# Rotary attention of a four-layer model: the causal mask of the row scores goes in on TensorE, VectorE takes plain maxima of two heads at once

**Trace summary.** The page is one execution under the profiler, slowest core; times in us unless marked ns, Lnnn a source line. Parts: engine busy times, 40 slices in busy tenths (PEclk is TensorE's granted clock), DMA queues, the critical chain, the costliest instruction groups (busy, mean ns, idle before and its releaser), DMA issues. The chain is left out here.

```text
span 6032.4 us, 97232 instructions
## 1 busy us (share of the span) xinstructions
PE 4713.6 (78%) x37160; PEld 2735.5 (45%) x37160; DVE 3697.0 (61%) x11081; ACT 1851.2 (31%) x2829; POOL 2161.3 (36%) x2704
## 2 busy tenths in 40 slices
PE   5979797979797979595877868778687786877772
PEld 3444445444444444363443544535435444354442
DVE  3646464646464646364768567686686766857765
ACT  2333343334333334242323224132331322412320
POOL 1323232323232222444525236153361443614525
PEclk9989898989898989797888888888888888888886
DMA  4000000000000000372000000000000000000000
GB/s 146 6 18 6 18 6 18 6 18 6 18 6 18 6 18 6 112 232 74 4 15 13 8 20 4 15 14 6 18 6 12 18 5 17 8 9 20 3 15 5
DMA packets 141914, 146.71 MB, mean 24 GB/s; under 512 B 31256, under 2 KB 126042, under 8 KB 141042
## 3 DMA queue, kind: packets, MB, share of 16 engines
q1 hardware_dynamic: 114274, 93.48, 5.3%
q0 software_dynamic: 18432, 37.79, 2.2%
q10 hardware_dynamic: 8736, 8.91, 0.5%
HBM read 69.64 MB, written 62.59 MB: 22 GB/s over the span
## 5 line engine op out<-in xcount | busy, mean ns | idle before, releaser
L792 DVE CUSTOM_DVE_ANT_0 twin<-twin,w_mask_row 128x512 f32<-128x512 f32 (+3 forms) x2048 | 951.0, 521 | 329.7 <-PE twin L1761 328.3
L1761 PE MATMUL twin<-arena 32*128 32x128 f32 (+3 forms) x4096 | 799.4, 517 | 39.6 <-DMA arena<-hres 16.8
L1779 PE MATMUL twin<-arena 32*128 32x128 f32 (+3 forms) x4096 | 784.2, 499 | 35.3 <-DVE arena L792 33.9
L1707 PE MATMUL twin<-w_ident_b 128*128 128x512 bf16 x1536 | 454.9, 450 | 383.7 <-DVE mv L752 157.9
L1435 ACT ACTIVATE arena<-twin 128x768 f32<-128x768 f32 (+1 forms) x544 | 479.3, 881 | 691.6 <-PE twin L1790 387.5
L1779 PEld LDWEIGHTS twin<-arena 32*128 32x128 f32 x4096 | 342.8, 195 | 471.7 <-issue 283.3
L695 POOL TENSOR_SCALAR ve<-mv 128x4 f32<-128x4 f32 x128 | 27.7, 216 | 1467.8 <-DVE mv L752 1467.2
L321 POOL DMA_INDIRECT got<-sorted_y,back x288 | 281.1, 976 | 539.6 <-ACT ring L1641 289.0
L1707 PEld LDWEIGHTS twin<-w_ident_b 128*128 128x128 bf16 x1536 | 157.7, 112 | 651.5 <-DVE mv L752 180.6
L313 POOL DMA_INDIRECT sorted_x<-got,w_mo_first_slots x288 | 282.4, 981 | 467.5 <-DVE ring L866 302.2
L1761 PEld LDWEIGHTS twin<-arena 32*128 32x128 f32 x4096 | 353.6, 204 | 196.8 <-issue 109.2
(11 more groups left out here) (440 smaller groups left out, 10008.1 us busy)
## 6 DMA issues: line engine op xcount, KB each, us to landing
sorted_y<-arena SPq DMA_DIRECT2D x96, 256.0 KB, 2.8
sorted_x<-zeros ACTq DMA_DIRECT2D x2, 4096.0 KB, 19.9
a<-sorted_x SPq DMA_DIRECT2D x64, 128.0 KB
b<-sorted_x SPq DMA_DIRECT2D x64, 128.0 KB, 2.5
hres<-sorted_x SPq DMA_DIRECT2D x64, 128.0 KB
sorted_x<-got,w_mo_first_slots POOLq DMA_INDIRECT x288
got<-sorted_y,back POOLq DMA_INDIRECT x288
x_out<-w_l_w SPq DMA_DIRECT2D x18, 256.0 KB, 2.3
```

Source lines behind the costliest of these rows:

```text
L792: last = dve.tensor_tensor_reduce(s[:, e, at:at + w], s[:, e, at:at + w], W["mask_row"][:, T - w:T], -1.0, 3e38, ALU.add, ALU.min, into)
L1707: pe.matmul(into, ident_b, ident_b.unsqueeze(1).broadcast_to([P, NT, P]), start=True, stop=True, skip_group_check=True)
L1761: last = pe.matmul(s[:, e, at:at + w], queries[r, P * i:P * (i + 1)], keys[r, 0:w], start=(at == 0), stop=True, skip_group_check=True)
L1779: last = pe.matmul(s[:, e, at:at + w], keys[r, P * m:P * (m + 1)], queries[r, P * m:T], start=(at == 0), stop=(tag == "l2"), skip_group_ch ...
```

**Starting point.**

| | us |
|---|---|
| median of 3 timed executions | 6046.7 (6040.18 to 6059.04) |
| span of the profiled execution | 6032.4 |
| TensorE (PE) matmuls busy | 4713.6 (78%) |
| TensorE weight loads (PEld) busy | 2735.5 (45%) |
| VectorE (DVE) busy | 3697.0 (61%) |
| ScalarE (ACT) busy | 1851.2 (31%) |
| GpSimd (POOL) busy | 2161.3 (36%) |
| VectorE masked maxima, line 792, both attentions, 2048 | 951.0, and 292.4 for the read of their accumulator |
| mean granted TensorE clock | 0.875 of full speed |

**Task.**

```python
def _L2_attn_ref(x, Wq, bq, Wk, bk, Wv, bv, Wo, bo):
    ...
    q = _rope(proj(Wq, bq), e)
    k = _rope(proj(Wk, bk), e)
    v = proj(Wv, bv)
    scale = jnp.sqrt(jnp.asarray(dh, x.dtype))
    att = jnp.einsum('bhqd,bhkd->bhqk', q, k) / scale
    causal = jnp.tril(jnp.ones((t, t), dtype=bool))
    att = jnp.where(causal[None, None], att, -jnp.inf)
    att = jax.nn.softmax(att, axis=-1)
    y = jnp.einsum('bhqk,bhkd->bhqd', att, v)
    y = y.transpose(0, 2, 1, 3).reshape(b, t, e)
    return jnp.einsum('bte,fe->btf', y, Wo) + bo
```

**Change tried.** In the rotary attention only, each step's scores are left open for accumulation, and TensorE adds two more matmuls, one for each head: identity (bf16, 128 x 128, stationary) times the last 128 columns of `mask_row`, into the diagonal block or blocks of the slot (128 columns in the first four steps of a quartet, 2 x 128 in the last two). VectorE replaces its two `tensor_tensor_reduce` (scores plus mask, minimum of the negated sum) for each row tile by one `tensor_reduce` (maximum, negated) over both heads, 128 x 2 x w, without the mask. The latent attention stays as it was.

```diff
@@ VectorE, maxima(c, u)
-                                for e in range(2):
-                                    j = 2 * (u % 2) + e
+                                j = 2 * (u % 2)
+                                if tag == "l2":
                                     at = 0
                                     for i in TILES_OF[u // 2]:
                                         w = P * (i + 1)
-                                        into = at_nmax[c % 4][:, i, j:j + 1] if tag == "l1" else at_shift[c % 2][
-                                            :, i, j, DH:DH + 1]
+                                        last = dve.tensor_reduce(at_shift[c % 2][:, i, j:j + 2, DH], s[:, :, at:at + w], AX,
+                                                                 ALU.max, negate=True)
+                                        at += w
+                                    last.then_inc(sg["l2_max"], 1)
+                                    return
+                                for e in range(2):
+                                    at = 0
+                                    for i in TILES_OF[u // 2]:
+                                        w = P * (i + 1)
                                         last = dve.tensor_tensor_reduce(
                                             s[:, e, at:at + w], s[:, e, at:at + w], W["mask_row"][:, T - w:T], -1.0, 3e38,
-                                            ALU.add, ALU.min, into)
+                                            ALU.add, ALU.min, at_nmax[c % 4][:, i, j + e:j + e + 1])
                                         at += w
-                                last.then_inc(sg[tag + "_max"], 1)
+                                last.then_inc(sg["l1_max"], 1)
@@ TensorE, scores(c, u)
                                         last = pe.matmul(s[:, e, at:at + w], queries[r, P * i:P * (i + 1)], keys[r, 0:w],
-                                                         start=(at == 0), stop=True, skip_group_check=True)
+                                                         start=(at == 0), stop=(tag == "l1"), skip_group_check=True)
                                     at += w
+                                if tag == "l2":
+                                    diagonal = slice(P * TILES_OF[u // 2][0], P * TILES_OF[u // 2][0] + P * len(TILES_OF[u // 2]))
+                                    masks = W["mask_row"][:, T - P:T].unsqueeze(1).broadcast_to([P, len(TILES_OF[u // 2]), P])
+                                    for e in range(2):
+                                        last = pe.matmul(s[:, e, diagonal], ident_b, masks, start=False, stop=True,
+                                                         skip_group_check=True)
                                 last.then_inc(sg[tag + "_scores"], 1)
```

**Estimate beforehand.** The prediction took VectorE to bound the rotary stages. Of 8 us saved in each stage it took back 3 to 4 us; eight times about -4.5 us gave -36 us, so 6010 us, range 5970 to 6065.

**Effect.** The edit cost 1.0% of the run time.

The kernel became slower: 6105.56 us (median; 6102.29 to 6119.42) against 6043.44 us for the kernel before in the same comparison, ratio 1.0103, 95% interval 1.0084 to 1.0122. The forecast was 6010 us, and the range ended at 6065 us.

A forecast was written before the change was run, and what follows sets the result against it.

The forecast's parts named there:

- VectorE bounds the rotary stages: Rotary stages: VectorE is the limit, busy for 100.37 of 105 us in the stage shown, against 86.89 for TensorE's matmuls.
- One reduce of two heads saves 0.12 us over two masked maxima, 64 us in all: VectorE's row maxima: 0.12 us saved for each of eight row tiles, 1 us a quartet, 8 us a stage, 64 us.
- A mask matmul costs 0.12 to 0.2 us, 1.5 to 2.4 us a quartet: TensorE in each quartet's six steps: twelve added mask matmuls at 0.12 to 0.2 us each, 1.5 to 2.4 us together.
- TensorE's 18 idle us in a stage take most of it in: Rotary stage: most mask work fits beside VectorE; scores arrive some 0.3 us later a step, 3 to 4 us taken back.
- The strongest way to the other side: Rotary stages: 12 to 19 us more makes TensorE the limit, each stage grows 2 to 4 us, about 6070 us; slower 0.18.

**Why the prediction was wrong.**

**The main cause.** The mask matmuls take all 128 rows of the array. In the first two quartets of each rotary stage TensorE writes nothing but row scores, and before the change neighbouring steps, which use different 32-row groups, ran side by side. The masks between them ended that, at a time when TensorE has just waited 2 us for its rows and is granted half its clock (1.2 GHz), as it was before the change too. A step of 512 columns took 2.33 us, where VectorE needed 1.23 us for its maxima, so TensorE became the limit there: these heads grew from 130.1 to 195.4 us over the eight stages, and the other parts from 688.9 to 689.6 us. That is the whole of the loss: 65.3 of the 68.3 us between the two profiled executions, or +62 us in the medians (6105.56 against 6043.44). With the masks left out of these two quartets alone the kernel took 6026.8 us, 0.9970 of before; with the masks given only 32 rows, which leaves three quarters of the mask out, 5998.4 us; with all masks, but two steps' scores written before the masks of both, 6026.8 us; and with nine matmuls that kept TensorE busy ahead of each stage, so that the clock stayed at 2.4 GHz in those two quartets, 6007.7 us.

**VectorE bounds the rotary stages: right for the kernel before.** With the plain reduce alone, and no masks in its row maxima, the kernel took 0.9961 (0.9947 to 0.9976) of its time before.

**One reduce of two heads saves 0.12 us over two masked maxima, 64 us in all: right in the cost, wrong in what it brings.** The new reduce of 1024 columns takes 1.13 us from start to start, as forecast, and VectorE's busy time fell by 56 us. But by itself the reduce shortened the stages by 30 us and not by 64: VectorE then waited more for scores, 9.1 us instead of 7.0 in the stage compared.

**A mask matmul costs 0.12 to 0.2 us, 1.5 to 2.4 us a quartet: right at full clock.** Behind the first two quartets of a stage, at full clock, the distance from the last score matmul to the next other work grew, over the six steps of a quartet, by 0.22, 0.12, 0.31, 0.12, 0.33 and 0.45 us, 1.55 us together. Part of it is not the masks' own time: after scores of 384 columns the mask begins at 413 ns, where the next score matmul used to begin at 316, and the matmul behind two masks starts 149 ns after the second. With masks of 32 rows that step cost 56 ns and not 313. The Trainium skill says in "TensorE: Matmul & The Clock Gate", Part 3, that a weight load overlaps matmuls in flight only when its row group is another, and in "TensorEngine Tiling (Array Packing)", Key Properties, that "Changing tiling mode (not just tile) drains the TensorE". The trace agrees with both and does not part them: 413 instead of 316 ns ahead of a mask, and no loss in the first two quartets when it has 32 rows.

**TensorE's 18 idle us in a stage take most of it in: this is the step that failed.** The prediction let TensorE's spare time hide most of the masks and took back only 3 to 4 of the 8 us that the reduce was to save in a stage; measured, the reduce alone saved 3.7 us a stage, and the masks took 12.0 us. The idle time was read from a mean over the whole stage, with a mean clock of 0.85, and from a window 3 us wider than the stage, which itself had 15.4 us of it (86.50 busy of 101.90). In the first two quartets, where TensorE writes row scores alone, the mean clock was 0.50 to 0.68 before and 0.51 to 0.56 after, TensorE has no other work that the masks could hide behind, and the score matmuls of one step use half of the row groups. The sum counted only what is added, not the overlap that is broken, and priced it with rows of another stretch. The strongest way to the other side that the prediction gave named the right engine, TensorE as the limit, but with 2 to 4 us a stage, 6070 us; it was 8 us, all of it in the first two quartets.

**In the rest of a stage the two parts cancel.** Behind the first two quartets, in the body of a stage, the masks add 29.6 us with the old maxima and 18.2 us with the new ones (671.4 to 689.6), about the 17.5 us that the reduce had saved. The bodies of single stages of the kernel after differ with their clock: 86.7 to 89.4 us at a mean of 0.87 to 0.89, 82.9 to 85.1 us at 0.93 or 0.94. Two of them, with TensorE's busy time first:

```profile
4033.00:4121.60 88.60, 82.50 (x655) 35.12 (x656) 73.25 (x87) 41.27 (x52) 66.39 (x43) 0.87 0.02 4
3643.60:3726.60 83.00, 76.92 (x657) 33.04 (x656) 73.80 (x87) 41.29 (x52) 65.93 (x43) 0.94 0.02 5
```

TensorE is busy for 93% of either, so with the masks it is probably the limit for much of the body too, which no run here shows by itself. What decides the clock within the body was not tried. The kernel with nine matmuls ahead of the stage had all its masks and yet 670.9 us in its bodies, as with the reduce alone; seven of them had a mean clock of 0.94 or more.

**What to carry to other kernels.**

Matmuls of 32 rows in different row groups run side by side, also across steps of a loop; one 128-row matmul between them costs its own time and that overlap, so collect several: with the masks of two steps together the first two quartets of a stage took 19.1 us at half clock, and not 24.1. Read an engine's spare time from the start of a stage as well as from its mean, with the granted clock of that stretch, and ask whether the clock is low just where the engine would become the limit. Work taken from the limiting engine pays only as far as the next engine in the ring allows: here 30 us of the stages for 56 us less of VectorE's work, with the reduce alone.

**What the runs showed of the hardware.**

In the kernel after, the granted clock fell from 1.00 to 0.50 between 4802 and 4806 us, just behind a wait of 2 us, and it stayed there until 4826 us although the records show TensorE busy for all of that time. Nine bf16 matmuls of 512 columns on all rows, 2.1 us in the place of that wait, kept it at 0.99 to 1.00 through the first two quartets of all eight stages; it fell 15.2 to 18.2 us after the stage began, right behind them.

The wait of 2 us is not always followed by the fall. In all eight stages of the kernels before and after, the clock fell within 3 us of the stage's start, but with the masks of two steps written together it fell only 13.0 to 13.5 us into four of the eight stages, and with masks of 32 rows 13.3 or 13.4 us into three, though TensorE had waited the same 2.0 us. What decides between the two was not tried.

"TensorE: Matmul & The Clock Gate" of the Trainium skill says in Part 1 that "the default state is throttled, and activity releases the throttle". The kernel with the nine matmuls agrees with that. In the kernel after, the clock stayed at 0.50 for some 20 us with TensorE busy in the records; here the measurement differs from what that sentence would lead one to expect, and the measurement decides.

The nine matmuls turned a ratio of 1.0103 into one of 0.9945, both against the kernel before, which had none of them.
